# Biases as a contraction row, gains applied on ScalarE, both variances of a double LayerNorm in one operation

### What is the reference?

```python
h = patches(x) @ conv_w + conv_b + pos                    # 576 tokens x 192 channels
# block 0: attention with numerator 1 + A + A*A/2, projection, residual, then a double LayerNorm
h = h + (mix(h) @ w_proj + b_proj)                        # "A0"
h = LN(h); n = LN(h) * ln1_g + ln1_b                      # norm "a": two deviations of the same rows
y = h + (softmax_attention(n) @ out_w.T + out_b)          # "A1"
y = y + gelu(y @ mlp_w1 + b1) @ mlp_w2 + mlp_b2           # "M"
# ln2, gate, four experts "E0" to "E3" of width 768, norm "b"
# block 1: a single-head attention "A2" (bias bv), norm "c" (double again),
#          12-head attention "A3" (b_proj), norm "n2", MLP "F"/"V1"/"V2" with branch weights gum, norm "d"
```

### What was edited?

- The output biases of the four attentions (`A0_bp`, `A1_bp`, `A2_bv`, `A3_bp`) become a 97th row of the projection weights, against a row of ones under `OT`. GpSimd's residual adds for them go, and VectorE adds the projection to `H` itself.
- Both shifted variances come from one VectorE operation with a table of two epsilons; the gains of the double norms are multiplied by (1 + eps)^-0.5 once, on GpSimd.
- "x" pieces with gains: ScalarE writes the whole rows, VectorE casts them and subtracts. Before, ScalarE wrote the high part and VectorE the whole rows, both from PSUM.
- The branch weights `gum` are applied at the second product's sums, no longer to the hidden units.
- The position rows get the convolution bias as a piece of its own ("cp"); the first block's patches are added in two steps. Half of the first low part of the qkv weights moves from GpSimd to VectorE ("ql").
- All four order lists and `IDLE` are new; the count of idle products goes from 66 to 60. The loads by token tile stand in both kernels alike.

```diff
-BROWS = ["conv_b", "A0_bp", "A1_bp", "mlp_b2", "A2_bv", "A3_bp", "fc2_b"]
+BROWS = ["conv_b", "mlp_b2", "fc2_b"]
...
 VECTOR_ORDER = [
-    ("qs", 0), ("c", 0), ("x", 0, 0), ("cs",), ("k", 0, 0), ("c", 1), ("x", 0, 1), ("W", 0, 0, 0), ("k", 0, 1),
+    ("cp", 0), ("qs", 0), ("c", 0), ("ql",), ("x", 0, 0), ("cs",), ("cp", 1), ("k", 0, 0), ("ws", 0, 0, 0), ("c", 1),
+    ("x", 0, 1), ("k", 0, 1), ("W", 0, 0, 0), ("W", 0, 0, 1), ("W", 0, 0, 2), ("W", 0, 0, 3), ("ws", 0, 0, 1),
...
 IDLE = {
-    ("k", 0, 0): 6, ("T", 0, 1, 0): 3, ("T", 0, 1, 3): 3, ("k", 1, 0): 2, ("O", 0, 1): 2, ("x", 1, 1): 1,
-    ("v", 1, 0, 0): 1, ("v", 1, 0, 1): 1, ("s", "M", 0): 1, ("x", 3, 0): 1, ("gate", 0): 3, ("x", 3, 1): 7,
-    ("gate", 1): 1, ("s2", 0): 1, ("z2", 0): 2, ("s2", 1): 5, ("v", 3, 0, 0): 1, ("v", 3, 0, 1): 2, ("v", 3, 1, 0): 4,
-    ("v", 3, 1, 1): 1, ("x", 6, 0): 2, ("W", 3, 1, 1): 5, ("O", 3, 1): 1, ("p", 3, 1): 4, ("h", "F", 1, 0): 3,
-    ("h", "V1", 1, 0): 1, ("h", "V1", 1, 1): 2,
+    ("k", 0, 0): 4, ("v", 0, 1, 0): 2, ("T", 0, 1, 0): 1, ("T", 0, 1, 1): 1, ("x", 2, 1): 1, ("s", "M", 0): 1,
+    ("h", "M", 1, 2): 1, ("x", 3, 0): 6, ("s", "M", 1): 3, ("h", "E0", 0, 1): 1, ("gate", 1): 1, ("x", 4, 0): 2,
+    ("s2", 0): 4, ("z2", 0): 2, ("x", 4, 1): 1, ("s2", 1): 5, ("t2", 1): 1, ("T", 3, 0, 1): 3, ("T", 3, 0, 3): 1,
+    ("p", 3, 0): 1, ("T", 3, 1, 0): 1, ("T", 3, 1, 3): 4, ("O", 3, 1): 1, ("s", "F", 0): 2, ("h", "F", 1, 0): 3,
+    ("h", "V1", 1, 0): 2, ("h", "V1", 1, 1): 3, ("s", "V1", 1): 2,
 }
...
                     for k in range(2):
-                        last = mm(g[:, t, :], OT[:, k, at:at + TILE], w[:, k, 0:DIM], start=(k == 0), stop=(k == 1))
+                        n = HALF + 1 - k
+                        last = mm(g[:, t, :], with_ones[0:n, k, at:at + TILE], w[0:n, k, 0:DIM], start=(k == 0), stop=(k == 1))
...
-                var = mv[:, at, 1]
-                if NORMS[norm] == 2:
-                    link(v.tensor_scalar(shifted_var[:, 1, at], var, 1.0 + EPS, EPS * EPS, ALU.mult, ALU.add))
-                v.tensor_scalar(shifted_var[:, 0, at], var, EPS, None, ALU.add).then_inc(
-                    pair_stats if len(ts) == 2 else third_stats, 1)
+                n = NORMS[norm]
+                v.tensor_tensor(shifted_var[:, 0:n, at], mv[:, at, 1].unsqueeze(1).broadcast_to([TILE, n, len(ts)]),
+                                epsilons[:, 0:n, 0:len(ts)], ALU.add).then_inc(pair_stats if len(ts) == 2 else third_stats, 1)
...
+            def patch_rows(b):
+
+                g = gslots(("c", b), TILE, BTILES)
+                lo = 0
+                if b == 0:
+                    lo = BTILES - 1
+                    dve.wait_ge(first_patches, 1)
+                    v.tensor_tensor(H[:, 0:lo, :], g[:, 0:lo, :], pos_sb[:, 0:lo, :], ALU.add).then_inc(dve_step, 1)
+                    steps[0] += 1
                 wait_full(dve, ("c", b))
-                out_of(("c", b), v.tensor_tensor(H[:, bt(b), :], gslots(("c", b), TILE, BTILES), pos_sb[:, bt(b), :], ALU.add))
+                at = slice(b * BTILES + lo, (b + 1) * BTILES)
+                out_of(("c", b), v.tensor_tensor(H[:, at, :], g[:, lo:BTILES, :], pos_sb[:, at, :], ALU.add))
...
+                for a, rows in ((0, slice(0, 128)), (1, slice(REST, 128))):
+                    if k in GAINS:
+                        dve.wait_ge(xs_whole, 2 * SCALED_X.index((k, b)) + a + 1)
+                        link(v.tensor_copy(upper[rows, a, :], whole[rows, a, :]))
+                    else:
+                        dve.wait_ge(xs_hi, 2 * PLAIN_X.index((k, b)) + a + 1)
+                    src = whole if k in GAINS else g
+                    v.tensor_tensor(lower if a == 0 else upper[0:REST, 1, :], src[rows, a, :], upper[rows, a, :].bitcast(F32),
+                                    ALU.subtract).then_inc(xs_lo, 1)
...
-                wait_resid(f"A{a}", b)
+                if a == 0:
+                    wait_emptied(dve, ("c", b))
+                else:
+                    dve.wait_ge(normed, NORMED[{1: "a", 2: "b", 3: "c"}[a], b])
...
-                    v.tensor_scalar(hid[HID_AT[rnd, b]][0][:, 2 * i:2 * i + 2, :].rearrange("p u t -> p (u t)"), tmp,
-                                    gum[:, j:j + 1], None, ALU.mult).then_inc(hid_hi, 1)
+                    v.tensor_copy(hid[HID_AT[rnd, b]][0][:, 2 * i:2 * i + 2, :].rearrange("p u t -> p (u t)"), tmp).then_inc(hid_hi, 1)
...
-                if (rnd, b) in BRANCH:
-                    j = BRANCH[rnd, b]
-                    v.scalar_tensor_tensor(out=lo, in0=tmp, scalar=gum[:, j:j + 1], in1=hi.bitcast(F32), op0=ALU.mult,
-                                           op1=ALU.subtract).then_inc(hid_lo, 1)
-                else:
-                    v.tensor_tensor(lo, tmp, hi.bitcast(F32), ALU.subtract).then_inc(hid_lo, 1)
+                v.tensor_tensor(lo, tmp, hi.bitcast(F32), ALU.subtract).then_inc(hid_lo, 1)
```

More of the change, by code:

```diff
@@ L178 @@
 SPLIT_X = [p[1:] for p in ORDER if p[0] == "x" and p[1] != X_OF[2]]
-BOTH_X = [x for x in SPLIT_X if x[0] in (1, 3, 5, 6)]
+SCALED_X = [x for x in SPLIT_X if x[0] in (1, 3, 5, 6)]
+PLAIN_X = [x for x in SPLIT_X if x[0] in (0, 2)]
 SPLIT_A = [0, 1, 3]
@@ L228 @@
 HIDDEN_NO, SECOND_NO, VALUES_NO = _numbered("h"), _numbered("s"), _numbered("v")
+READS_FIRST = {}
+for _p in ORDER:
+    if _p[0] in ("k", "q", "vt"):
+        READS_FIRST.setdefault(_p[1:], _p[0])
 NORMS = {"a": 2, "ln2": 1, "b": 1, "c": 2, "n2": 1, "d": 1}
@@ L259 @@
 SECOND_BANKS["s", "V1", 1] = 0
-RESIDUAL_AT = {("vt", 0, 0): ("A0", 0), ("c", 1): ("A0", 1)}
+RESIDUAL_AT = {}
 for _b in range(2):
-    RESIDUAL_AT[("nh", "a", _b)] = ("A1", _b)
     RESIDUAL_AT[("p", 1, _b)] = ("M", _b)
     RESIDUAL_AT[("n", "ln2", _b)] = ("E", _b)
-    RESIDUAL_AT[("n", "b", _b)] = ("A2", _b)
-    RESIDUAL_AT[("nh", "c", _b)] = ("A3", _b)
     RESIDUAL_AT[("n", "n2", _b)] = ("F", _b)
@@ L284, in tower @@
         qkv_sb = {a: qkv_at[a % 2] for a in range(4)}
-        proj_sb = {a: sb(f"proj{a}_sb", [HALF, 2, DIM]) for a in range(4)}
-        proj3s_sb = sb("proj3s_sb", [HALF, 2, DIM])
+        proj_sb = {a: sb(f"proj{a}_sb", [HALF + 1, 2, DIM]) for a in range(4)}
+        proj3s_sb = sb("proj3s_sb", [HALF + 1, 2, DIM])
         raw = [sb("raw_w1", [128, 2, HIDDEN]), sb("raw_w2", [128, HK, DIM])]
@@ L304, in tower @@
         gsum = sb("gsum", [128, 3])
-        gscale = sb("gscale", [HALF, 1])
+        gscale = sb("gscale", [HALF + 1, 1])
         idle = sb("idle", [128, 1])
-        browss = sb("browss", [128, 2, DIM])
+        browss = sb("browss", [128, DIM])
         keys = sb("keys", [128, 2 * IMAGES * HHEADS * SEQ])
@@ L321, in tower @@
         QT = sb("QT", [HALF, 2, TOKENS])
-        KT = sb("KT", [HALF, 2, TOKENS])
+        with_ones = sb("KT", [HALF + 1, 2, TOKENS])
+        KT = with_ones[0:HALF]
         OT = KT
@@ L352, in tower @@
         mhalf = sb("mhalf", [TILE, 2, BTILES])
+        epsilons = sb("epsilons", [TILE, 2, BTILES])
         L = sb("L", [TILE, TILES, EXPERTS])
@@ L399, in tower @@
         ones_set = sem("ones_set")
+        first_patches = sem("first_patches")
         conv_hi, conv_lo = sem("conv_hi"), sem("conv_lo")
         warm_set = sem("warm_set")
+        bias_row = sem("row_of_ones_set")
         kb_dve = sem("keys_spread_dve")
@@ L415, in tower @@
         rstd = sem("rstd_ready")
+        epsilons_set, gains_scaled = sem("epsilons_set"), sem("gains_scaled")
         normed = sem("normed")
@@ L420, in tower @@
         qs_hi, qs_lo = sem("qkv_hi"), sem("qkv_lo")
-        xs_sum = sem("x_unsplit")
+        xs_whole = sem("x_unsplit")
         hid_hi, hid_lo = sem("hid_hi"), sem("hid_lo")
@@ L443, in wait_emptied @@
             if turn[0] == "x" and turn[1:] in SPLIT_X:
-                i = SPLIT_X.index(turn[1:])
-                eng.wait_ge(xs_hi, 2 * (i + 1))
-                if turn[1:] in BOTH_X:
-                    eng.wait_ge(xs_sum, 2 * (BOTH_X.index(turn[1:]) + 1))
-                else:
-                    eng.wait_ge(xs_lo, 2 * (i + 1))
+                if turn[1:] in SCALED_X:
+                    eng.wait_ge(xs_whole, 2 * (SCALED_X.index(turn[1:]) + 1))
+                else:
+                    eng.wait_ge(xs_hi, 2 * (PLAIN_X.index(turn[1:]) + 1))
+                    eng.wait_ge(xs_lo, 2 * (SPLIT_X.index(turn[1:]) + 1))
                 return
@@ L587, in patches @@
                                             [p[:, k, :] for p in conv_parts], k == 0, k == PATCH_K - 1)
+                    if b == 0 and t == BTILES - 2:
+                        last.then_inc(first_patches, 1)
                 last.then_inc(full, 1)
@@ L615, in project @@
                 claim((n, a, b))
-                if n == "k":
+                if n == READS_FIRST[a, b]:
                     wait_emptied(pe, ("x", X_OF[a], b))
@@ L643, in project_out @@
                 pe.wait_ge(loaded[f"proj{a}"], 16)
+                if (a, b) == (0, 0):
+                    pe.wait_ge(bias_row, 1)
                 claim(turn)
```

(147 more changed lines are left out.)

### What did one profiled run look like?

One profiled execution on the slowest core, in us unless ns is written; L12 is line 12 of the kernel. 1 busy time (PEld: TensorE's weight loads), 2 busy tenths in 40 slices (PEclk: granted clock), 3 DMA queues, 4 the chain that ended last, 5 costly groups with the idle time before them and its releaser, 6 DMA issues.

```text
span 303.1 us, 6662 instructions
## 1 busy us (share of the span) xinstructions
PE 284.0 (94%) x2668; PEld 255.6 (84%) x2668; DVE 209.9 (69%) x474; ACT 167.8 (55%) x332; POOL 65.5 (22%) x69
## 2 busy tenths in 40 slices
PE   8799999989999999999999999989998999999991
PEld 5797987868788889999999999788887878898991
DVE  2594568788867495893624836748897998476985
ACT  1367874347877367374857550841476548716420
POOL 0365802150230210400000000304116045010401
PEclk9999999988999999999999999999999999999997
DMA  6990003000301103114030402202000000000001
GB/s 208 363 333 1 2 3 107 0 0 2 117 34 45 63 1 94 66 16 168 2 104 12 137 37 80 58 4 58 2 0 2 0 2 1 2 2 0 2 26 32
DMA packets 6926, 16.59 MB, mean 55 GB/s; under 512 B 1165, under 2 KB 3889, under 8 KB 6897
## 3 DMA queue, kind: packets, MB, share of 16 engines
q1 hardware_dynamic: 5840, 15.05, 15.3%
q10 hardware_dynamic: 1056, 1.13, 1.4%
HBM read 15.29 MB, written 0.88 MB: 53 GB/s over the span
## 4 chain that ended last, share of the span: by engine, by line
PE 75%; DVE 13%; issue 5%; ACT 5%; POOL 1%; POOLq 0%; DVEq 0%; ACTq 0%
PE R L555 7%; PE R L556 6%; PE R L557 6%; PE G L562 5%; PE G L566 4%; PE G L564 4%; PE G L563 4%; PE G L565 4%; PE R L714 4%; PE R L680 4%; PE G L650 4%; PE G L630 3%; PE G L662 2%; PE G L544 2%; PE R L695 2%
## 5 line engine op out<-in xcount | busy, mean ns | idle before, releaser
L1015 ACT ACTIVATE hid_tmp<-G,hcols_sb 128x288 f32<-128x288 f32 x84 | 37.1, 494 | 33.6 <-PE G L566 25.1
L555 PE MATMUL R<-w_parts,hid_hi 128*96 128x192 f32 x216 | 54.7, 253 | 0.1
L556 PE MATMUL R<-w_parts,hid_hi 128*96 128x192 f32 x216 | 54.4, 252 | 0.0
L557 PE MATMUL R<-w_parts,hid_lo 128*96 128x192 f32 x216 | 54.3, 252 | 0.0
L1525 POOL TENSOR_TENSOR rs<-shifted_var,mhalf 96x2 f32<-96x2 f32 (+2 forms) x24 | 17.6, 733 | 149.0 <-DVE shifted_var L1143 148.9
L1296 DVE TENSOR_TENSOR hid_lo<-hid_tmp,hid_hi 128x576 fp32r<-128x576 f32 x33 | 25.1, 771 | 16.8 <-ACT hid_hi L1027 16.8
L555 PEld LDWEIGHTS R<-w_parts,hid_hi 128*96 128x96 f32 x216 | 34.8, 161 | 0.7 <-issue 0.7
L557 PEld LDWEIGHTS R<-w_parts,hid_lo 128*96 128x96 f32 x216 | 34.9, 162 | 0.0
L556 PEld LDWEIGHTS R<-w_parts,hid_hi 128*96 128x96 f32 x216 | 34.9, 162 | 0.0
L1027 ACT ACTIVATE hid_hi<-hid_tmp 128x576 fp32r<-128x576 f32 x33 | 22.6, 685 | 3.1 <-PE R L557 2.1
L1302 DVE TENSOR_TENSOR w_parts<-raw_w,w_parts 128x768 fp32r<-128x768 f32 (+1 forms) x24 | 19.8, 851 | 5.9 <-ACT w_parts L1044 5.8
(11 more groups left out here) (181 smaller groups left out, 716.7 us busy)
## 6 DMA issues: line engine op xcount, KB each, us to landing
raw_w<-in_ew SPq DMA_DIRECT2D x4, 768.0 KB, 4.3
raw_w<-in_ew SPq DMA_DIRECT2D x4, 576.0 KB, 4.6
keys<-in_x SPq DMA_DIRECT2D x3, 288.0 KB, 5.2
keys<-in_x SPq DMA_DIRECT2D x1, 864.0 KB, 10.5
raw_w<-in_mw SPq DMA_DIRECT2D x1, 768.0 KB, 14.8
raw_w<-in_fw SPq DMA_DIRECT2D x1, 768.0 KB, 4.7
brows_sb<-in_brows SPq DMA_DIRECT2D x1, 675.5 KB, 12.3
values<-in_conv_w ACTq DMA_DIRECT2D x2, 288.0 KB, 4.6
```

The source lines that it names most:

```text
L555: mm(o, w[0], m[0], start=start, stop=False)
L556: mm(o, w[0], m[1], start=False, stop=False)
L557: return mm(o, w[1], m[0], start=False, stop=stop)
L1015: out_of(turn, A(tmp[:, u, :], gbanks(turn, 128, BLOCK)[:, u, :], ACT.Gelu, bias=hcols_sb[:, bias, 2 * i + u:2 * i + u + 1]))
```

### How fast was the old version?

| | before |
|---|---|
| median of the runs | 304.4 us |
| profiled execution, its own time | 304.99 us |
| span of its profile | 303.1 us |
| mean granted TensorE clock | 0.987 |
| TensorE matmul (PE) busy | 284.0 us, 94% |
| TensorE weight load (PEld) busy | 255.6 us, 84% |
| VectorE (DVE) busy | 209.9 us, 69% |
| ScalarE (ACT) busy | 167.8 us, 55% |
| GpSimd (POOL) busy | 65.5 us, 22% |
| PE share of the chain that ended last | 75% |
| DVE share of that chain | 13% |

### What did the forecast say?

The prediction took TensorE to bound the kernel. Start 1.2, fillers 1.0, clock 0.8, transposes with gains 1.0 and last MLP 0.7 summed to 4.7 us saved, so 299.7 us, range 295.0 to 303.8.

### What happened to the run time?

New time over old: 1.0157, so slower.

The kernel after takes 309.77 us (median of four runs, 309.25 to 310.56) beside 305.07 us for the kernel before in the same session: a ratio of 1.0157, 95% interval 1.0112 to 1.0202. The change makes the kernel slower by 1.6%; 299.7 us had been forecast.

The account below looks back on a forecast made before the run.

Parts of the forecast that it names:

- the forecast's first: TensorE, busy for 284.0 of 303.1 us, keeps its matmuls unchanged: a bias as row 97 of a contraction adds no columns.
- The way to slower that the forecast named: VectorE behind a weight cast before the second block's patches: 3 us stall plus 1.7 us clock fall, about 307 us; slower 0.09.
- An earlier start: At the first patch product, VectorE's bias and patch adds (0.76 and 0.77 us) shrink to 0.35 us on the chain: 1.2 us saved.
- The idle products: Idle matmuls filling TensorE's waits, 0.24 us each, fall from 66 to 60: 1.4 us, counted as 1.0 us.
- the plainer subtraction in the last MLP: In the last MLP a 934 ns VectorE operation becomes a plain subtraction: counted as 0.7 us.
- The low clock around the second block's double norm: From 66 to 72 us, clock 0.60 and 0.83 loses about 1.7 us; less GpSimd and VectorE work there: 0.8 us counted.
- The casts of the transposed tokens: Two 576 ns VectorE passes from PSUM become two 0.2 us SBUF casts: 5.6 us of VectorE, 1.0 us on TensorE's path.

### Why was the prediction wrong?

The main cause of the measured outcome: with the bias as row 97, the loads of the projection weights run on one DMA engine (25 GB/s at a share of 0.07 of sixteen engines, where the kernel before had 356 GB/s) and hold up the loads behind them. The first MLP weights land at 31.5 us, where the kernel before could cast them at 21.1 us; ScalarE and VectorE, which run their lists in order, stand at that cast, and TensorE waits 8.1 us for the second block's patches and comes back at half the clock. With the tensors padded to 112 rows, and nothing else changed, the kernel took 299.01 us in place of 309.77.

- **The step that failed** was the forecast's first: that TensorE's matmuls stay as they are since a bias as row 97 of a contraction adds no columns. For TensorE this is so: the projection's products had a mean of 328 ns in the kernel before, and have 332 ns with 97 rows and 325 ns with 96 in the kernel after. But the sum took the row to be free everywhere, and put its load at nothing without a reason. A row of zeros in the loads of the kernel before, which no product reads, made that kernel 12.0 us slower (316.93 us).
- **The way to slower that the forecast named had the place but not the cause or the size.** It put VectorE behind a weight cast ahead of the second block's patches, at 3 us, with 1.7 us of low clock, and gave 307 us and a chance of 0.09 for slower. These two terms make 4.7 us and so take 299.7 us back to 304.4 us only; 307 us is not their sum. The wait was 8.1 us. The cast's place alone was harmless: with the projection weights padded to 112 rows the early cast stays and the kernel takes 299.01 us; with the 97-row loads left and the cast moved back it takes 299.51 us.
- **The total of the forecast gains, 4.7 us, was near, in part by luck.** With 112 rows the gain on the kernel before was 304.95 - 299.01 = 5.9 us, but the terms do not each hold. An earlier start had 1.2 us: with 112 rows the first transpose came at 12.54 us in place of 13.26, and the first keys at 15.27 in place of 15.58, so 0.7 and then 0.3 us. The add of the bias to the position rows, meant to run early, waits 5.9 us for its load there (7.2 us in the kernel after) and ends at 10.74 us, where the sum of the patches starts at 11.58 us with a cast in between. The idle products (1.0 us) and the plainer subtraction in the last MLP (0.7 us) were priced by no run.
- **The low clock around the second block's double norm** had 0.8 us. With 112 rows, the granted clock from 66 to 72 us is 1.00, where it was 0.60 and 0.83, and the time from the second projection to the third falls from 28.57 to 22.66 us. Part of these 5.9 us is work moved ahead: from the first projection to the second the time grows from 14.50 to 16.61 us, so that 3.8 us are left, of 7.1 us between the two spans. Which part of them is the clock, which the shorter norm and which the moved pieces was not tried: the three idle products in that stretch are gone too, and the order of the pieces is another. That the dip cost time at all is not shown: of seven executions of the kernel before, the one with the highest mean clock (0.995) took 304.95 us, and two at 0.991 and 0.992 took 304.47 and 304.14 us.
- **The casts of the transposed tokens** were put at 0.2 us, a quarter of the 1,152-column cast, and measured 0.31 us each, so that a pair costs 0.62 and not 0.4 us; the subtraction in the last MLP went from 0.93 to 0.78 us as forecast. The forecast left out what the branch weights cost where they went: the last sums grew from 254 to 310 ns (96 columns), and, with 112 rows, the time from the last product to the end from 7.7 to 8.1 us.

### What carries over to other kernels?

Look at a change of a tensor's shape as a change of its load too: the number of rows can decide over how many DMA engines it is spread, and here a 97th row took a load from sixteen (a share of 1.02, 356 GB/s) to one (0.07, 25 GB/s). Pad the rows, as from 97 to 112 here (299.01 us), or put such loads behind all that is needed soon (298.78 us). And before a piece that waits for a transfer is placed early in an in-order list, ask what stands behind it if that transfer comes 10 us late.

### What did the runs show of the hardware?

- A load of 97 rows of 1.5 KB moved at about 25 GB/s. The next load's issue on that queue then stood for 8.35 us (0.50 us when the load ahead had 96 rows, 0.50 us with 112): the issuing engine itself is held, and the load after that one was issued only at 13.36 us (5.67 us in the kernel before).
- A load of more bytes can be the faster one: 168 KB in 112 rows left the queue free, 145.5 KB in 97 rows did not.
- The idle stretch costs more than its length. From the second block's first transpose to the first projection the kernel after took 18.90 us, and with 112 rows, at full clock, 17.52 us. In the kernel after TensorE was idle from 28 to 34 us, its clock was at 0.50 over that stretch, and it stayed at 0.50 from 34 to 38 us with TensorE busy for 3.7 of 4 us, then 0.92 in the next microsecond. In the kernel before with a row of zeros it was 0.50 from 34 to 44 us, with TensorE busy for 9.1 of 10 us.
